# Parts of queries and keys by 128-partition operations, and a quad's transfers begun by three engines

**Profiler page.** One profiled execution on the slowest core, in us unless ns is written; L12 is line 12 of the kernel. 1 busy time (PEld: TensorE's weight loads), 2 busy tenths in 40 slices (PEclk: granted clock), 3 DMA queues, 4 the chain that ended last, 5 costly groups with the idle time before them and its releaser, 6 DMA issues. The chain is left out here.

```text
span 1632.5 us, 20102 instructions
## 1 busy us (share of the span) xinstructions
PE 1335.2 (82%) x6408; PEld 783.8 (48%) x6408; DVE 1294.7 (79%) x2123; ACT 803.7 (49%) x1324; POOL 143.2 (9%) x157
## 2 busy tenths in 40 slices
PE   5999999956778787887868778787878558999998
PEld 3444444434434444343444434344433236888886
DVE  6888878457778878787887868787887467999998
ACT  2266666625444545444454444444544225666665
POOL 3312222111000000000000000000000001111110
PEclk9999999877789989898999989898988779999999
DMA  5600110002777777768677777867786607666663
GB/s 183 206 28 27 38 43 2 2 1 58 167 180 167 169 171 179 161 145 198 154 160 180 171 161 160 195 159 167 158 189 147 154 15 164 156 153 154 153 153 78
DMA packets 82089, 216.53 MB, mean 133 GB/s; under 512 B 22080, under 2 KB 31936, under 8 KB 77824
## 3 DMA queue, kind: packets, MB, share of 16 engines
q1 hardware_dynamic: 81840, 215.18, 56.3%
q10 hardware_dynamic: 144, 0.07, 0.0%
HBM read 54.07 MB, written 9.96 MB: 39 GB/s over the span
## 5 line engine op out<-in xcount | busy, mean ns | idle before, releaser
L861 PE MATMUL a_out_ps<-a_probsT,a_v 128*64 128x512 f32 x1024 | 296.5, 695 | 176.2 <-issue 176.2
L1011 ACT ACTIVATE a_probs<-a_scores,a_neg_max 128x1024 f32<-128x1024 f32 x256 | 285.1, 1114 | 236.1 <-DVE a_neg_max L919 234.5
L919 DVE TENSOR_REDUCE a_neg_max<-a_scores 128x1 f32<-128x1024 f32 x256 | 309.6, 1209 | 92.8 <-PE a_scores L850 90.0
L928 DVE STREAM_TRANSPOSE a_turned<-a_probs 128x1024 f32<-128x1024 f32 x256 | 316.1, 1235 | 30.0 <-DMA a_probsT<-a_turned 24.4
L849 PE MATMUL a_scores<-a_k_hi,a_q 128*128 128x512 f32 x512 | 229.0, 447 | 9.1 <-ACT a_probs L1011 5.9
L861 PEld LDWEIGHTS a_out_ps<-a_probsT,a_v 128*64 128x64 f32 x1024 | 68.4, 152 | 306.2 <-issue 306.2
L850 PE MATMUL a_scores<-a_k_lo,a_q 128*128 128x512 f32 x512 | 211.4, 413 | 0.0
L579 ACT ACTIVATE a_probsT<-a_slots 128x1024 f32<-128x1024 f32 (+1 forms) x192 | 153.3, 810 | 105.5 <-PE a_slots L401 104.1
L849 PEld LDWEIGHTS a_scores<-a_k_hi,a_q 128*128 128x128 f32 x512 | 103.2, 202 | 105.6 <-issue 48.9
L1302 ACT ACTIVATE silu<-gate 128x512 f32<-128x512 f32 x132 | 79.0, 599 | 98.0 <-PE gate L1258 97.9
L1358 DVE TENSOR_TENSOR h_lo<-h,h_hi 128x512 fp32r<-128x512 f32 x132 | 113.0, 856 | 0.1
(11 more groups left out here) (191 smaller groups left out, 2116.5 us busy)
## 6 DMA issues: line engine op xcount, KB each, us to landing
a_probsT<-a_turned SPq DMA_DIRECT2D x1024, 128.0 KB, 2.4
moe_comb<-comb_dram SPq DMA_DIRECT2D x64, 512.0 KB, 6.4
a_k_hi<-a_k_hi SPq DMA_DIRECT2D x64, 128.0 KB, 2.3
a_k_lo<-a_k_lo SPq DMA_DIRECT2D x64, 128.0 KB, 2.3
moe_w<-moe_w_dram SPq DMA_DIRECT2D x33, 192.0 KB, 4.8
a_q<-stacks_dram SPq DMA_DIRECT2D x32, 128.0 KB, 2.7
a_k<-stacks_dram SPq DMA_DIRECT2D x8, 512.0 KB, 3.8
stacks_dram<-a_probsT SPq DMA_DIRECT2D x6, 512.0 KB, 5.0
```

The source lines that it names most:

```text
L861: last = nc.tensor.matmul(out_ps[rows, :], v[:, s % BATCH, k, rows], probsT[:, (L1_PER * n + h) % plan.RING, :, k, :], start=k == 0, stop= ...
L919: nc.vector.tensor_reduce(neg_max[:, i:i + 1], scores[:, u % plan.SLOTS, :], axis=AX.X, op=ALU.max, negate=True).then_inc(max_ready, 1)
L928: nc.vector.transpose(turned[:, m % plan.TURNED, :, :, t, :], probs[:, u % plan.PROBS, :].rearrange("p (k c i) -> p c k i", c=4, i=32)).th ...
L1011: nc.scalar.activation(probs[:, u % plan.PROBS, :], scores[:, u % plan.SLOTS, :], ACT.Exp, bias=neg_max[:, j:j + 1], accum_out=sums[:, n % ...
```

**Old kernel.**

| | before |
|---|---|
| median of 3 runs | 1639.72 us |
| the profiled execution, its span | 1634.32 us, 1632.5 us |
| PE busy | 1335.2 us (82%) |
| VectorE (DVE) busy | 1294.7 us (79%) |
| ScalarE (ACT) busy | 803.7 us (49%) |
| GpSimd (POOL) busy | 143.2 us (9%) |
| DMA, mean rate | 133 GB/s |

**Task.**

```python
x = x + _L0_attn_ref(_layernorm(x), ...)     # 16 heads of 8, causal
x = x + _L0_ffn_ref(_layernorm(x), ...)      # spectral mixing
x = x + _L1_attn_ref(_layernorm(x), ...)     # 16 heads of 64, full
x = x + _L1_ffn_ref(_layernorm(x), ...)      # 64 experts, top 6, one shared
...
def _L1_attn_ref(hidden_states, Wq, Wkv, Wo, bo):
    HEADS, DIM_HEAD = (16, 64)
    scale = DIM_HEAD ** (-0.5)
    q = hidden_states @ Wq
    kv = hidden_states @ Wkv
    k, v = jnp.split(kv, 2, axis=-1)
    ...                                      # to (batch * heads, 1024, 64)
    scores = jnp.einsum('bid,bjd->bij', q, k) * scale
    probs = jax.nn.softmax(scores, axis=2)
    out = jnp.einsum('bij,bjd->bid', probs, v)
    ...                                      # back to (2, 1024, 1024)
    return out @ Wo + bo
```

**Modification.** High and low parts are made by one operation of 128 partitions each, into new buffers `part_hi` and `part_lo` of two slots. SyncE then places them by transfers: 8 for a piece of keys, 4 for a piece of queries, 24 a step. A quad's 16 transfers are begun by SyncE (8, from the first two source bands), ScalarE (4, from the last band, two after each of two exponentials) and GpSimd (4, from the third band), which have a semaphore of their own. The value matmuls begin one unit later.

```diff
-    VALUES_AT = [[], [], [], [0, 1], [2], [3, 4], [5], [6, 7], [], [], [], [0], [1, 2], [3, 4], [5], [6, 7]]
+    VALUES_AT = [[], [], [], [], [0, 1], [2, 3], [4, 5], [6, 7], [], [], [], [], [0, 1], [2, 3], [4], [5, 6, 7]]
...
+        part_hi, part_lo = sb("part_hi", [P, 2, HALF], F32R), sb("part_lo", [P, 2, HALF], F32R)
...
-            def copy_keys(s, half):
-                columns = slice(half * HALF, (half + 1) * HALF)
-                sp.wait_ge(qk_taken, plan.QK * s + half + 1)
+            def place_part(s, n):
+                columns, is_key = piece(n)
+                b = s % BATCH
+                sp.wait_ge(qk_taken, plan.QK * s + n + 1)
                 for h, rows in enumerate(HALVES):
-                    for part in (k_hi, k_lo):
-                        sp.dma_start(part[HALVES[1 - h], s % BATCH, h, columns].bitcast(F32),
-                                     part[rows, s % BATCH, h, columns].bitcast(F32)).then_inc(keys_in, 16)
+                    if is_key:
+                        for to in HALVES:
+                            sp.dma_start(k_hi[to, b, h, columns].bitcast(F32),
+                                         part_hi[rows, n % 2, :].bitcast(F32)).then_inc(part_placed[n % 2], 16)
+                            sp.dma_start(k_lo[to, b, h, columns].bitcast(F32),
+                                         part_lo[rows, n % 2, :].bitcast(F32)).then_inc(part_placed[n % 2], 16)
+                    else:
+                        sp.dma_start(q[rows, b, h, columns].bitcast(F32),
+                                     part_hi[rows, n % 2, :].bitcast(F32)).then_inc(part_placed[n % 2], 16)
+                        sp.dma_start(q[HALVES[1 - h], b, h, columns].bitcast(F32),
+                                     part_lo[rows, n % 2, :].bitcast(F32)).then_inc(
+                            part_placed[n % 2], 16)
...
-                for a, from_band in enumerate(BANDS):
-                    for c, to_band in enumerate(BANDS):
-                        sp.dma_start(probsT[to_band, m % plan.RING, a].rearrange("p k i -> p (k i)"),
-                                     turned[from_band, m % plan.TURNED, c].rearrange("p k t i -> p (k t i)")).then_inc(quad_in[m % plan.RING], 16)
+                for a in range(2):
+                    for c in range(4):
+                        sp.dma_start(in_place(m, a, c), as_turned(m, a, c)).then_inc(quad_in[m % plan.RING], 16)
...
             def low(s, n, bank):
-                columns, is_key = piece(n)
-                b = s % BATCH
-                dve.wait_ge(qk_hi, L1_PER * (plan.QK * s + n + 1))
-                for h, rows in enumerate(HALVES):
-                    if is_key:
-                        last = nc.vector.tensor_tensor(k_lo[rows, b, h, columns], bank[rows, :],
-                                                       k_hi[rows, b, h, columns].bitcast(F32), ALU.subtract)
-                    else:
-                        last = nc.vector.scalar_tensor_tensor(q[HALVES[1 - h], b, h, columns], bank[rows, :], L1_SCALE,
-                                                              q[rows, b, h, columns].bitcast(F32), ALU.mult, ALU.subtract)
-                last.then_inc(qk_taken, 1)
+                dve.wait_ge(qk_hi, plan.QK * s + n + 1)
+                out, high = part_lo[:, n % 2, :], part_hi[:, n % 2, :].bitcast(F32)
+                if piece(n)[1]:
+                    nc.vector.tensor_tensor(out, bank, high, ALU.subtract).then_inc(qk_taken, 1)
+                else:
+                    nc.vector.scalar_tensor_tensor(out, bank, L1_SCALE, high, ALU.mult, ALU.subtract).then_inc(qk_taken, 1)
...
             def high(s, n, bank):
-                columns, is_key = piece(n)
                 act.wait_ge(qk_products, plan.QK * s + n + 1)
-                for h, rows in enumerate(HALVES):
-                    nc.scalar.activation((k_hi if is_key else q)[rows, s % BATCH, h, columns], bank[rows, :], ACT.Copy,
-                                         scale=1.0 if is_key else L1_SCALE).then_inc(qk_hi, 1)
+                if n >= 2:
+                    act.wait_ge(part_placed[n % 2], placed(s, n - 2))
+                elif s:
+                    act.wait_ge(part_placed[n % 2], placed(s - 1, n + 2))
+                nc.scalar.activation(part_hi[:, n % 2, :], bank, ACT.Copy,
+                                     scale=1.0 if piece(n)[1] else L1_SCALE).then_inc(qk_hi, 1)
...
+            def place_part_of_quad(m, columns):
+                act.wait_ge(turned_ready, QUAD * (m + 1))
+                if m >= plan.RING:
+                    act.wait_ge(values_done, (m - plan.RING) // L1_PER + 1)
+                for c in columns:
+                    act.dma_start(in_place(m, 3, c), as_turned(m, 3, c)).then_inc(quad_in[m % plan.RING], 16)
...
                 if u + 1 < U:
                     exponentials(u + 1)
+                if QUAD <= u < U + QUAD and u % QUAD < 2:
+                    place_part_of_quad(u // QUAD - 1, (0, 1) if u % QUAD == 0 else (2, 3))
...
+            def place_part_of_quad(m):
+                pool.wait_ge(turned_ready, QUAD * (m + 1))
+                if m >= plan.RING:
+                    pool.wait_ge(values_done, (m - plan.RING) // L1_PER + 1)
+                for a in (2,):
+                    for c in range(4):
+                        nc.gpsimd.dma_start(in_place(m, a, c), as_turned(m, a, c)).then_inc(quad_in_pool[m % plan.RING], 16)
...
-            for g in range(1, L1_PASSES):
-                split(g)
+            for u in range(U):
+                if (g := plan.weights_at(u, plan.SPLIT_AT)) is not None:
+                    split(g)
+                if u % QUAD == QUAD - 1:
+                    place_part_of_quad(u // QUAD)
```

More of the change, by code:

```diff
@@ L737, in full_attention @@
     BANDS = [slice(32 * i, 32 * (i + 1)) for i in range(4)]
-    COPIES = QB * L1_PER * 2 * 16
+    KEY, QUERY = 8 * 16, 4 * 16
     with ExitStack() as ctx:
@@ L759, in full_attention @@
         qk_products, qk_hi, qk_taken = sem("qk_products"), sem("qk_hi"), sem("qk_taken")
-        v_products, v_taken, keys_in = sem("v_products"), sem("v_taken"), sem("keys_in")
+        v_products, v_taken = sem("v_products"), sem("v_taken")
+        part_placed = [sem("part_placed0"), sem("part_placed1")]
         scores_ready, max_ready, probs_ready = sem("scores_ready"), sem("max_ready"), sem("probs_ready")
         turned_ready, quad_in = sem("turned_ready"), [sem(f"quad_in{i}") for i in range(plan.RING)]
+        quad_in_pool = [sem(f"quad_in_pool{i}") for i in range(plan.RING)]
         values_done, inv_ready, wide_ready = sem("values_done"), sem("inv_ready"), sem("wide_ready")
@@ L770, in piece, with as_turned, in_place, placed @@
             return slice(n % 2 * HALF, (n % 2 + 1) * HALF), n < 2
+        def as_turned(m, a, c):
+            return turned[BANDS[a], m % plan.TURNED, c].rearrange("p k t i -> p (k t i)")
+        def in_place(m, a, c):
+            return probsT[BANDS[c], m % plan.RING, a].rearrange("p k i -> p (k i)")
+        def placed(s, n):
+            return s * (KEY + QUERY) + KEY + QUERY * (n // QB)
         def by_tile(tokens):
@@ L798, in place_quad @@
                     sp.wait_ge(values_done, (m - plan.RING) // L1_PER + 1)
-                for a, from_band in enumerate(BANDS):
-                    for c, to_band in enumerate(BANDS):
-                        sp.dma_start(probsT[to_band, m % plan.RING, a].rearrange("p k i -> p (k i)"),
-                                     turned[from_band, m % plan.TURNED, c].rearrange("p k t i -> p (k t i)")).then_inc(quad_in[m % plan.RING], 16)
-            for half in range(QB):
-                copy_keys(0, half)
+                for a in range(2):
+                    for c in range(4):
+                        sp.dma_start(in_place(m, a, c), as_turned(m, a, c)).then_inc(quad_in[m % plan.RING], 16)
+            for n in range(plan.QK):
+                place_part(0, n)
             for u in range(U):
@@ L808, in _ @@
                     load_weights(g)
-                if (made := plan.piece_at(u)) is not None and made[1] < QB:
-                    copy_keys(*made)
+                if (made := plan.piece_at(u)) is not None and made[1] < plan.QK:
+                    place_part(*made)
                 if u % QUAD == QUAD - 1:
@@ L840, in score @@
                 if u % plan.PER_STEP == 0:
-                    pe.wait_ge(qk_taken, plan.QK * s + 3)
-                    pe.wait_ge(keys_in, COPIES * (s + 1))
+                    pe.wait_ge(part_placed[0], placed(s, 2))
+                    pe.wait_ge(part_placed[1], placed(s, 1))
                 if u % plan.PER_STEP == plan.PER_BLOCK:
-                    pe.wait_ge(qk_taken, plan.QK * (s + 1))
+                    pe.wait_ge(part_placed[1], placed(s, 3))
                 wait(pe, probs_ready, u - plan.SLOTS + 1)
@@ L856, in values @@
                     for m in (L1_PER * n, L1_PER * n + 1):
```

(6 more changed lines are left out.)

**Predicted.** The ring of three probsT buffers was taken to bound the second attention: of 10.6 us of PE waits 5.5 go and 2.5 come back, so 3 us a step over 16 steps, about 45 us, giving 1595 us, range 1556 to 1650.

**Outcome.** Run time went up by 1.1%.

The changed kernel took 1657.46 us (median of 4 runs, 1655.07 to 1661.78) against 1640.77 us before: ratio 1.0108, 95% interval 1.007 to 1.0146. It is slower by about 17 us or 1.1%, and the interval excludes an equal time. The forecast was 1595 us, faster.

A forecast was written before the change was run, and what follows sets the result against it.

The forecast's parts named there:

- The ring as the bound: Second attention: three probsT buffers close the loop; an odd quad waits for the previous block's values; PE waits 10.6 us a step.
- SyncE's starts as what fills it: After the wait for values, SyncE starts a quad's 16 transfers in 10.06 us, 0.63 us each; the last lands 2.4 us later.
- 5.5 us a step: Second attention: the part of PE's 10.6 us of waits a step expected to go.
- The added traffic: Second attention: 88 transfers of 128 KB a step instead of 72, 0.58 us each, so 51 us of a step.
- 2.5 us a step for ScalarE's starts and fuller queues: Second attention: loss set against the gain on PE's waits; ACT's own starts are 16 x 0.6 us, partly between exponentials.
- The halved operations: Second attention: four low operations a step instead of eight save DVE 2.7 us; ACT saves 2.4 us.
- A quad in place 11.7 us after its buffer is free: Second attention, after the change: 16 x 0.58 + 2.4 us until a quad lands, against 12.5 before.
- The way to the other side: Starts by ACT or Pool cost far over 0.6 us, delaying exponentials and quads; 1 us more a step, 1656 us; slower 0.17.

**Why the prediction was wrong.**

The main cause of the slower time is the placement of the parts: 16 transfers more a step (24 instead of 8), of which SyncE has 20 to start in the first half of a step, in one in-order program with the quads. Twelve of them stand between the first two quads of a step. The second of these, an odd quad, needs a buffer of the ring, and SyncE's share of it starts 2.9 to 10.5 us after the buffer is free, 7.1 us on average over 14 steps of the profiled execution. PE's next value matmul then starts 18.2 us after the buffer is free. With the quads split and the values later, but the parts made and copied as before, these are 0.1 and 11.1 us, and the kernel took 1527.9 us; the placement takes that to 1657.5 us.

Sixteen added transfers into an unread buffer, at the same places of SyncE's program and with the old operations, took it to 1665.2 us, so the transfers, with what waits for them, explain all of that cost. With 8 KB instead of 128 KB in each it still took 1626.2 us, and with a quarter of the rows 1612.7 us. So of the 137 us some 85 are the starts, 39 go with the bytes, and some 13, or none, with the rows: the intervals of the last two kernels (0.9879 to 0.9942 and 0.9812 to 0.9891) overlap.

Point by point:

- **The ring as the bound, and SyncE's starts as what fills it: right, and undersized.** The forecast gave the later values and the split quads together 5.5 us a step, 88 us, without working the 5.5 out. They are worth 63 us (1638.8 to 1575.8 us by the later values alone) and 48 us more, 111 us or 6.9 us a step.
- **The added traffic was priced as load on the DMA engines: this step failed.** The forecast took 88 transfers at 0.58 us of DMA time, found 51 us, less than a step, and set 2.5 us a step for ScalarE's starts and fuller queues. It never laid out SyncE's program: 8 keys, 8 of the even quad, 8 keys, 4 queries, then 8 of the odd quad. The placement costs 8.1 us a step (130 / 16). Moving 12 placements behind the odd quad gave back 44 us; letting GpSimd begin all 24 gave back 60 us with all bytes kept.
- **The halved operations as a saving of 2.7 us on VectorE and 2.4 us on ScalarE a step: measured in the profile, little of it seen in time.** VectorE waits in this loop (busy 39.5 of 57 us). With the same number, places and bytes of SyncE's transfers, the old operations took 1665.2 us against 1657.5 us: about 8 us for the 43 us (16 x 2.7) of VectorE, and the intervals of the two ratios overlap (1.013 to 1.0219 and 1.007 to 1.0146), so it may be none.
- **A quad in place 11.7 us after its buffer is free: met at one odd quad of a step, missed at the other.** Where nothing stands ahead, at the second, PE resumes after 11.6 us; at the first after 18.2 us. Even the 11.6 us are not the forecast's sum, which has a landing of 2.4 us: a transfer landed 3.5 to 4.4 us after its start, and SyncE had only 8 to start. Slow landing was not the loss: the 1527.9 us kernel has landings of 4.2 to 5.0 us. The starts of 10.06 us that the forecast took for an odd quad were those of an even one (at 799.27 us, between two groups of keys' copies), which waits for no value matmul. The odd quad of that step starts at 814.99 us, and PE resumes 13.0 us later, against the 12.5 us that the forecast reckoned with, so the slip changed little:

```profile
814.99 39.55 SPq L801 DMA_DIRECT2D a_probsT<-a_turned  x48
...
827.98 1.97 PE L861 MATMUL a_out_ps<-a_probsT,a_v 128*64 128x512 f32 x4 [5.26 <-issue]
```

- **The way to the other side named the wrong engines.** It let starts by ScalarE or GpSimd cost far over 0.6 us. Their medians are 0.53 and 0.49 us, and they came in time. Late was SyncE. That this way was priced at 1656 us, next to the measured 1657.5, is chance.
- **A second victim was not seen:** the load of the next heads' weights stands in the same program behind the placements, so ScalarE waited for it up to 7.8 us every second step of the stretch, with PE behind it. Over the whole attention these waits are 54.6 us, against 2.6 in the 1527.9 us kernel; they overlap in part with the delay of the odd quad.

A page's rule points the same way as the failed pricing. The Trainium skill, DMA: Bandwidth & Descriptors, Issuing engines are not separate DMA queues, says that starting transfers on several engines only saves the sequencer's time to start them, "which is usually small relative to the DMA itself". In this case that time isn't small: a start takes 0.6 us, and a transfer of 128 KB took 0.58 us of the DMA engines in the kernel before (73.9% of 480 us for 608 of them) and landed 2.4 us after its start. Halving SyncE's share of the quads was worth 48 us.

With the keys' high and low part in one buffer, half as many starts for the same bytes (256 KB each) gave about 8 us, with overlapping intervals (1.0044 to 1.01 against 1.007 to 1.0146). They didn't free SyncE: the starts ahead of the odd quad took it 9.4 us instead of 9.9, the four of queries up to 2.4 us each, with the DMA engines at 0.86 to 0.89 of busy. What stays open is why these starts stretch. Open is also what remains where SyncE is nearly in time. With 12 placements behind the odd quad it was 0.5 us late on average and the kernel still took 85 us more than 1527.9. With all placements begun by GpSimd it was 1.6 us late and PE resumed after 16.1 us, 69 us more. The first has new waits for the slots of the part buffers, the second DMA engines over 90% busy in stretches; neither was taken away alone. Starts and bytes do not simply add, and the split of 85, 13 and 39 us holds for this order of taking things away.

**What to carry to other kernels.**

When a change adds transfers, write down the in-order program of the engine that begins them, with 0.6 us a start as a lower bound (here 12 starts, in every second step 13, took 9.9 us on average beside two other starting engines), and look for the start that a ring waits for: what stands ahead of it was the main cost here, not the mean load of the DMA engines. Try the parts of a combined change alone; here two of three parts gave 111 us and the third took 130 us. Operations saved on an engine that waits in the loop pay for no transfers.

**What the runs showed of the hardware.**

- A start on SyncE took nearly as long for 8 KB as for 128 KB: the medians by line of the kernel are 0.597 to 0.610 us for 8 KB in 64 rows, and 0.597 to 0.776 us for 128 KB, most of them at 0.60 to 0.61. For 256 KB in twice the row pieces the median was 0.665 us. The Trainium skill, DMA: Bandwidth & Descriptors, Rules for kernel authors, advises joining small transfers, as under 64 KB one pays mostly overhead; the start times agree, as 8 KB cost a start of 0.6 us too. The join from 128 to 256 KB gave the kernel only about 8 us.
- Starts are longer on average when several engines start transfers. In the same 480 us SyncE's starts took 0.610 us on average before (12 of 612 over 0.8 us), and 0.745 us in the changed kernel (105 of 475). Single long ones come with SyncE alone too, up to 2.134 us at the quads. At the keys' starts of 64 rows none did: with SyncE beginning everything they took 0.608 us at most, in the changed kernel up to 1.771 us.

```profile
L801 SPq DMA_DIRECT2D a_probsT<-a_turned x544: 507/591/2134, 700.0 to 1174.5; - x182
```

```profile
L807 SPq DMA_DIRECT2D a_k_hi<-a_part_hi x60: 496/597/608, 727.9 to 1171.5; - x60
```

```profile
L808 SPq DMA_DIRECT2D a_k_hi<-a_part_hi x68: 496/600/1771, 705.9 to 1170.5; - x68
```

(Duration in ns, min/median/max: the quads' starts before the change; the keys' starts with SyncE beginning everything, all parts placed; the same in the changed kernel.)

- Three queues move more than one. Back to back from SyncE alone, transfers ran at 208 GB/s (131072 bytes in 0.63 us); with quads begun by SyncE and ScalarE and the placement by GpSimd, slices of 12 us reached 273 GB/s, which is 0.48 us for 128 KB. The 0.58 us per transfer taken from one queue was therefore not the floor of the DMA engines.
- PE was slower after a pause: after 10.38 us without a matmul eight value matmuls took 3.68 us, where eight before the pause took 1.94 us. A late quad costs more than its wait.
